# Two transformer layers on one core: self-attentions grouped ahead of cross-attentions

## The chip, the cores and the metric

One core of a Trainium2 chip runs the whole program. The metric is the time of one execution on the device in microseconds; the median of the runs before is 2204.52 (2201.14 to 2205.17).

## The reference

The input x is one sequence of 2048 tokens of width 256; all attention has 16 heads of 16. Two layers follow each other:

- **Layer 0** halves the sequence. Each half attends to itself; then each half's queries attend to the other half's keys and values; then each half goes through an MLP with GELU. Ahead of each of the three stands a layer norm with a shift and a scale, and behind it a gate; these come from a vector of two context rows.
- **Layer 1** is a decoder layer: self-attention over all 2048 tokens with a mask, layer norm; cross-attention to a context of 1601 rows, layer norm; an MLP with ReLU, layer norm.

```python
x0 = x0 + g_msa * mha(mod(ln(x0)))            # and x1 likewise
ox = attend(qx, ky, vy) @ proj; oy = attend(qy, kx, vx) @ proj
x  = x + g_mca * (ox | oy);  x = x + g_mlp * mlp(mod(ln(x)))
x = ln(x + mha(x, x, mask)); x = ln(x + mha(x, ctx)); x = ln(x + relu_mlp(x))
```

All is float32. The mask of the inputs leaves, for every query, the same 512 keys (the last quarter).

## The kernel before

**Stages.** Work goes by chunks of 512 tokens, 0 to 3. An attention of one chunk is four *units*, one for each group of four heads (`hg`). The stages are L0's self-attention (chunks 0, 1, 2, 3, 1024 keys), L0's cross-attention (2, 3, 0, 1; 1024 keys), L1's self-attention (512 keys, `p2`) and L1's cross-attention (1601 keys, `p3`). The program looks at the mask on the chip and takes the branch `fast` for a mask of the kind above; only this branch is changed and runs here.

**A unit's work.** A unit goes through its keys in tiles of 128, two *steps* to a tile, so it has 16 steps in L0, 8 in L1's self-attention and 26 in its cross-attention. A step multiplies keys with queries into two score banks (`s`, line 1476), and ScalarE takes their exponentials (line 1691, two instructions in a step). Each second step multiplies the probabilities of the tile before with the values (`pv`, line 1523).

**Maxima.** The softmax subtracts each row's maximum, which has to be known before the unit's first step. So while one unit runs, the maxima of the next are made: a *task* is two score matmuls of 512 keys (line 1497) and two reductions of VectorE (line 1774), with a rotation of three PSUM banks between them. A unit has 17 tasks in L0, 9 in L1's self-attention and 27 in its cross-attention (each counts one closing task). The closing task begins a chain: VectorE joins the parts, GpSimd splits the result into two bf16 halves (lines 2008 and 2010), TensorE transposes them (line 1554), VectorE copies, and a DMA on ScalarE's queue moves the rows into the query tile (`QS<-mr`). There they are two extra rows of the contraction, so that scores come out with the maximum taken off.

**Where the maxima fall.** `attention` (from line 756 on) gives unit k's tasks the steps between `opens[k-1]` and `opens[k]`:

```python
opens = [0] + [max(begin[k - 1] + 1, begin[k - 1] + size[k - 1] - LEAD) for k in range(1, total)]
```

They end LEAD steps ahead of the unit, but never before the unit ahead has begun. For a unit that follows one of 8 steps that bound holds with a LEAD of 9 and of 7. The tasks are spread evenly over those steps, so a cross unit behind a self unit has 27 tasks in 8 steps, three or four in each.

**Projections and the rest.** All other work (layer norms, projections of queries, keys and values, output projections, MLPs) are chains of small pieces with waits counted in steps. `work` is a queue of chains, each posted with the number of the unit by which it is due; the chain with the smallest due time that can start is taken. `ends_track` is a second such queue for the output and norm of layer 1; a chain that begins with a name as "sa2" can start when chunk 2's self-attention has been put out. `bg_step` lets each queue do one piece, once in a step, after the step's own matmuls. When the first maxima of a new chunk begin, `bg_until` makes up at once for all that is due by then.

**Queries and keys.** A projection's result is split into three bf16 parts by GpSimd, written to memory (`scr<-S`) and read back in another arrangement (`QS<-scr`, `KS<-scr`, six transfers for one chunk), all on SP's queue. The query tile has two slots, used in turn by the chunks in the order of the attentions. Rows for a slot in use are held; when the user's last unit has ended they are queued in `slow` with MOVE = 9 steps to wait, and certain pieces of side work (`flush_slow`) send them off at once.

**Order.** `order` in `fast` gives the sequence of chunk and stage; `post`, `post_sa` and `post_ca` post the chains that follow a chunk's attention. Before, the fourth self-attention (chunk 1) stands behind the first cross-attention (chunk 2): its input, chunk 1 after layer 0's MLP, comes last.

Of the kernel before, what the change touches and what calls it, by code (L numbers as in the profile page):

```python
# [27 lines left out]
VW = 288  # L28
QK = [f"L1_xattn_{p}_{k}" for p in ("sa", "ca") for k in ("qw", "kw", "qb", "kb")]

LEAD = 9
FIN = 2
MOVE = 9
SPLIT = (2, 3, 3)
# [24 lines left out]
def xattn_kernel(nc, I, out):  # L59
    ctx = ExitStack()  # L60
    with ctx:
# [145 lines left out]
        def now():  # L207
            return [("m_ready", n["m_ready"]), ("s_ready", n["s_ready"]), ("pv_done", n["pv_done"])]
# [115 lines left out]
        def q_steps(c, slot, bc, buf=0, quick=False):  # L324
            return do_qk(True, 512, 0, bc, 0, slot, f"q_in{slot}", None, buf, quick)

        def k_steps(col, cols, name, over, bc, buf=0, quick=False):
            return do_qk(False, cols, 256, bc + 2, col, 0, name, over, buf, quick)

        def v_steps(kt0, cols, key, over, woff=512, buf=0):  # L330
            nt = (cols + 127) // 128

            def tiles(t0):
                it = item("v")
                it.kt0, it.cols, it.woff, it.buf, it.over = kt0, cols, woff, buf, over
                it.t0, it.t1 = t0, min(nt, t0 + 2)
                xt_state(it)
                it.w, it.vb = n["wkv_in"], n["vb_in"]
                take_m(it)
                mark["xt_free", buf] = it.m_ready  # L340
                mark["wkv_free"] = it.m_ready
                it.done = up("v_done")
                give_m(it, ("v_done", it.done))
                mark["vb_free"] = mark["v", key] = it.done
            return [(1, lambda t0=t0: tiles(t0)) for t0 in range(0, nt, 2)]
# [361 lines left out]
        slow = []  # L707
# [76 lines left out]
        def attention(seq, first=True, beyond=(), beside=(), early=None, begun=(), held=None):  # L784


            every = list(seq) + list(beyond)

            def start(k, early=None):
                u = Unit(*every[k])  # L790
                made[k] = u
                return max_tasks(u, early)

            flush_later()
            made = {}
            total = len(every)
            if first:
                for j, task in enumerate(start(0, early)):
                    for f in task:
                        f()  # L800
                    fin_step()
                    if j % 3 == 1 and j // 3 < len(beside):
                        beside[j // 3]()
                fin_step(True)
            size = [2 * len(ph.kts(c)) for ph, c, _, _ in every]
            begin = [sum(size[:i]) for i in range(total)]
            opens = [0] + [max(begin[k - 1] + 1, begin[k - 1] + size[k - 1] - LEAD) for k in range(1, total)]
            k, left, m, step, lo = (1, list(begun), len(begun), 0, 0) if begun else (0, [], 0, 0, 0)
            span = opens[1]
            for i, (ph, c, qs, hg) in enumerate(seq):  # L810
                u = Unit(ph, c, qs, hg)
                fg = exp_steps(u, held)
                for f, after in fg[:-1]:
                    if not left and k + 1 < total and (k == 0 or step >= opens[k]):
                        k += 1
                        if every[k][3] == 0:
                            bg_until(unit0[0] + k)
                            flush_later()
                            flush_slow()
                            assert taken[every[k][2]]  # L820
                        left = start(k)
                        m = len(left)
                        lo = step
                        span = max(1, opens[k] - lo)
                    step += 1
                    now_ = []
                    if left:
                        want = m if step - lo >= span else -(-(step - lo) * m // span)
                        while m - len(left) < min(want, m):
                            now_.append(left.pop(0))  # L830
                    for task in now_[:-1]:
                        for g in task:
                            g()
                    for g in now_[-1][:1] if now_ else ():
                        g()
                    f()
                    for g in now_[-1][1:] if now_ else ():
                        g()
                    if after is not None:
                        after()  # L840
                    fin_step()
                    if side and step % 3 == 2:
                        side.pop(0)()
                    bg_step()
                if k == i + 1:
                    while left:
                        for g in left.pop(0):
                            g()
                    fin_step(True)

                def held(end=fg[-1], ph=ph, c=c, qs=qs, hg=hg):
                    if hg == 0:
                        flush_norms(1)
                    end()
                    if hg == 3:
                        taken[qs] = False
                        if qs in held_rows:
                            slow.append([MOVE, held_rows.pop(qs)])
                        ph.post(c, qs)
            unit0[0] += len(seq)  # L860
            if beyond:
                return left, held
            held()

        def ln_mod(c, g):
            return [(4, lambda: do_stats(c, 1e-6)), (7 if g == 0 else 3, lambda: do_xnorm(c)), (3, lambda: do_xt("mod", c, g))]

        def kv_l0(c, g, slot=None):
            over = mark.get("ks_over", []) + mark.get(("half_over", c // 2), [])
            return (ln_mod(c, g) + k_steps(512 * c, 512, f"k_in{c}", over, 4 * g) + v_steps(4 * c, 512, c, over)  # L870
                    + (q_steps(c, slot, 4 * g) if slot is not None else []))

        def q_l0(c, slot, g):
            return ln_mod(c, g) + q_steps(c, slot, 4 * g)
# [1 line left out]
        def x_q(c, slot, p, then=None):  # L876

            return ([(0, lambda: need_q(p)), (3, lambda: do_xt("x", c))] + q_steps(c, slot, 8 if p == "sa" else 12)
                    + ([(0, lambda: need_q(then))] if then else []))
# [213 lines left out]
        def fast():  # L1093
# [39 lines left out]
            def post(c, qs):  # L1133
                if c == 2:
                    work.post(25, out_l0(2, 1) + [(0, lambda: slow.append([6, lambda: gate_bias(2, I["L0_xattn_mlp_fc2_b"])]))])
                    work.post(28, mlp0(2))
                elif c == 3:
                    work.post(29, out_l0(3, 1))
                    work.post(31, mlp0(3))
                    work.post(32, sa_kv(now()))  # L1140
                    work.post(32, x_q(2, 0, "sa"))
                    work.post(36, x_q(3, 1, "sa"))
                    work.post(44, ctx_kv(0, 512, 4, now()))
                    work.post(44, ctx_kv(3, 512, 4, now()))
                elif c == 0:
                    work.post(33, out_l0(0, 1))
                    work.post(36, mlp0(0))
                    work.post(40, x_q(0, 0, "sa", "ca"))
                else:
                    work.post(36, out_l0(1, 1) + [(0, lambda: slow.append([6, l1_out_start]))], 0)  # L1150
                    work.post(44, ctx_kv(1, 512, 4, now()))
                    work.post(44, ctx_kv(2, 512, 4, now()))
                    work.post(44, [("sa2", lambda: None)] + x_q(2, 1, "ca", "sa"), 0)
                    work.post(48, x_q(1, 0, "sa", "ca"))
                    work.post(52, [("sa3", lambda: None)] + x_q(3, 1, "ca"))
                    work.post(56, [("sa0", lambda: None)] + x_q(0, 0, "ca"))
                    work.post(60, [("sa1", lambda: None)] + x_q(1, 1, "ca"))
                    work.post(47, mlp0(1) + [(0, lambda: slow.append([6, l1_mlp_start]))])

            def end_l1(due, c, p):  # L1160
                ends_track.post(due, out_l1(c, p), key=f"{p}{c}")

            def post_sa(c, qs):
                end_l1({2: 44, 3: 48, 0: 52, 1: 60}[c], c, "sa")

            def post_ca(c, qs):
                if c == 1:
# [6 lines left out]
            p1, p3 = phase_l0(1, post), phase_ca(512, 4, post_ca)  # L1174
            p2 = Phase(lambda c: (0, 512), lambda c: [("k", "k_insa"), ("k", "row_in")], lambda c: [(128 * i, i, 128) for i in range(4)],
                       lambda c: ["sa"], post_sa)
            order = [(p1, 2), (p1, 3), (p1, 0), (p1, 1), (p2, 2), (p2, 3), (p2, 0), (p3, 2),
                     (p2, 1), (p3, 3), (p3, 0), (p3, 1)]
            attention([(ph, c, i % 2, hg) for i, (ph, c) in enumerate(order) for hg in range(4)], first=False,
                      begun=begun, held=crossed)  # L1180
            at["tail"] = True
# [984 lines left out]
```

## Time and profile before

| | us |
|---|---|
| median of three runs | 2204.52 |
| the profiled execution | 2205.17 |
| its span, first to last instruction | 2203.3 |
| TensorE busy | 1991.3 (90%) |
| VectorE busy | 1539.9 (70%) |
| ScalarE busy | 1293.3 (59%) |
| GpSimd busy | 565.4 (26%) |
| mean granted clock of TensorE | 0.945 |

Engines are PE (TensorE; PEld its weight loads), DVE (VectorE), ACT (ScalarE), POOL (GpSimd) and SP (the queue of most DMAs; SPq and ACTq are issues of DMAs). A row of a window gives start and end, the length, each engine's busy time with its number of instructions, the granted clock as a share of 2.4 GHz, the mean share of the DMA engines that is busy, and GB/s. A row of a timeline gives start, length, engine, line, operation and operands, how many instructions it merges, and in brackets how long the engine was idle before it and what ended that. Layer 1 runs from 1131.8 us on.

### The profile page before, as it was taken

The numbers are of one execution on the slowest core, as the hardware profiler recorded it, in microseconds if no ns is written. First come the engines' busy times: TensorE is split into PE (matmuls) and PEld (weight loads), VectorE is DVE, ScalarE is ACT, GpSimd is POOL, SyncE is SP. The second block draws the span as 40 slices with busy tenths as digits, with TensorE's granted clock in tenths as the row PEclk, the third lists the DMA queues.
The fourth block names the chain that finished last, engine by engine and source line by source line (L and its number), as shares of the span: only waits on it lengthen the run. The fifth ranks groups of instructions, "written<-read, shape, count | busy, mean of one in ns | idle before, by whom it ended". The sixth has DMA issues, their size and how long they took to land. (4 is left out here: it accounts for less than half of the span.)

```text
span 2203.3 us, 33892 instructions
## 1 busy us (share of the span) xinstructions
PE 1991.3 (90%) x12890; PEld 769.1 (35%) x12890; DVE 1539.9 (70%) x2841; ACT 1293.3 (59%) x2406; POOL 565.4 (26%) x537
## 2 busy tenths in 40 slices
PE   5898998998979899998999988999899999999976
PEld 3333222332323343533533432332253334334315
DVE  5777797797857658476376557896847996896704
ACT  1155585566746676764775653678335874684670
POOL 1135775751123211032022332210204001102100
PEclk8699999999989999999999997999799999999988
DMA  6733423422243202035024422200211020000000
GB/s 155 154 86 87 128 83 83 106 59 49 64 89 77 62 6 55 20 73 121 4 62 102 92 61 73 59 21 14 42 40 37 4 50 3 14 17 4 13 16 12
DMA packets 97338, 126.67 MB, mean 57 GB/s; under 512 B 25325, under 2 KB 82014, under 8 KB 92046
## 3 DMA queue, kind: packets, MB, share of 16 engines
q1 hardware_dynamic: 94862, 123.89, 23.7%
q8 instruction: 103, 1.69, 0.3%
q10 hardware_dynamic: 2304, 0.53, 0.1%
q14 instruction: 69, 0.57, 0.1%
HBM read 89.95 MB, written 24.74 MB: 52 GB/s over the span
## 5 line engine op out<-in xcount | busy, mean ns | idle before, releaser
L1691 ACT ACTIVATE PT<-ps 128x512 f32<-128x512 f32 (+1 forms) x2112 | 1109.0, 601 | 700.1 <-PE ps L1476 696.2
L1774 DVE TENSOR_REDUCE mx<-ps 128x1 f32<-128x512 f32 x2048 | 1283.7, 681 | 263.8 <-PE ps L1497 261.1
L1497 PE MATMUL ps<-KS,QS 49*128 49x512 bf16 x2048 | 744.2, 399 | 124.1 <-DVE mx L1774 63.5
L1476 PE MATMUL ps<-QS,KS 51*128 51x512 bf16 (+3 forms) x4224 | 816.7, 388 | 11.3 <-DMA QS<-mr 11.0
L1523 PE MATMUL ps<-PT,Vt 128*32 128x512 f32 (+1 forms) x4224 | 584.3, 626 | 0.0
L1497 PEld LDWEIGHTS ps<-KS,QS 49*128 49x128 bf16 x2048 | 188.0, 95 | 734.1 <-DVE mx L1774 454.8
L1476 PEld LDWEIGHTS ps<-QS,KS 51*128 51x128 bf16 (+3 forms) x4224 | 235.8, 96 | 238.6 <-ACT PT L1691 64.8
L2008 POOL CAST nm<-nm 128x16 bf16<-128x16 f32 x64 | 12.7, 198 | 513.2 <-DVE nm L1787 513.1
L1523 PEld LDWEIGHTS ps<-PT,Vt 128*32 128x32 f32 (+1 forms) x4224 | 84.2, 109 | 150.2 <-issue 147.5
L1618 PE MATMUL ps<-XT,big 128*128 128x256 f32 x512 | 126.7, 398 | 3.5 <-ACT big L1747 2.6
L1630 PE MATMUL ps<-big 128*128 128x256 f32 x512 | 114.8, 382 | 1.6 <-DVE big L1909 1.6
L1618 PEld LDWEIGHTS ps<-XT,big 128*128 128x128 f32 x512 | 96.9, 196 | 42.5 <-ACT big L1747 18.0
L2027 POOL CAST S<-xn 128x1024 bf16<-128x1024 f32 (+1 forms) x26 | 26.2, 1009 | 331.7 <-issue 218.2
L1582 PE MATMUL ps<-XT,wA 128*128 128x512 f32 (+1 forms) x216 | 106.8, 620 | 2.5 <-issue 0.9
L1630 PEld LDWEIGHTS ps<-big 128*128 128x128 f32 x512 | 96.0, 190 | 23.5 <-DVE mx L1774 6.3
L2082 POOL TENSOR_SCALAR big<-big 128x512 bf16<-128x512 int32 x64 | 95.9, 1499 | 1.9 <-DMA big<-in_mask_1x1xSxS_ik 1.9
L2052 POOL TENSOR_TENSOR x<-x,xn 128x512 f32<-128x512 f32 x24 | 30.5, 1270 | 240.1 <-DVE xn L1876 240.0
L1606 PE MATMUL ps<-wP,OD 128*128 128x256 f32 x256 | 65.9, 416 | 18.9 <-DVE OD L1865 11.7
L1876 DVE TENSOR_TENSOR xn<-ps,G 128x512 f32<-128x512 f32 x24 | 16.6, 692 | 82.7 <-PE ps L1630 54.3
L2085 POOL TENSOR_TENSOR big<-big 128x512 bf16<-128x512 bf16 x60 | 69.3, 1155 | 5.0
L1747 ACT ACTIVATE big<-ps,colb 128x256 f32<-128x256 f32 x96 | 39.5, 472 | 50.4 <-PE ps L1618 50.1
L1880 DVE TENSOR_TENSOR x<-ps,x 128x512 f32<-128x512 f32 (+1 forms) x25 | 16.7, 669 | 72.2 <-PE ps L1630 50.4
(110 smaller groups left out, 1100.8 us busy)
## 6 DMA issues: line engine op xcount, KB each, us to landing
scr<-S SPq DMA_DIRECT2D x27, 768.0 KB, 3.7
big<-in_mask_1x1xSxS_ik SPq DMA_DIRECT2D x16, 1024.0 KB, 5.2
QS<-scr SPq DMA_DIRECT2D x32, 384.0 KB, 9.6
KS<-scr SPq DMA_DIRECT2D x24, 384.0 KB, 8.7
QS<-scr SPq DMA_DIRECT2D x32, 256.0 KB, 6.1
ON<-Oe SPq DMA_DIRECT2D x256, 32.0 KB, 1.9
OD<-scr_r SPq DMA_DIRECT2D x32, 256.0 KB
KS<-scr SPq DMA_DIRECT2D x24, 256.0 KB, 4.8
```

Of the source, the lines that this page charges most:

```text
L1476: z = eng.matmul(ps[0:w, it.bank[1 - j], :], KS[lo:hi, part, pr, col:col + w], QS[lo:hi, part, u.qs, pr, :], start=part == 0, stop=part == ...
L1497: return eng.matmul(mbank(it)[:, 0:w], QS[lo:lo + MR, 0, u.qs, pr, 128 * it.tq:128 * it.tq + 128], KS[lo:lo + MR, 0, pr, it.lo:it.hi], sta ...
L1523: z = eng.matmul(ps[32 * j:32 * j + 32, 7, :], Vt[0:w, vt, lo:lo + 32], PT[0:w, it.pt * 4 + j, :], start=it.i == 0, stop=it.i == len(u.kts ...
L1582: z = eng.matmul(mbank(it)[:, 0:it.cols], wA[:, a, lo:lo + 128], XT[it.buf][:, a, 0:it.cols], start=a == 0, stop=a == 1)
L1606: z = eng.matmul(mbank(it)[:, 256 * t:256 * t + 256], OD[:, a, lo:lo + 128], wP[:, a, :], start=a == 0, stop=a == 1)
L1618: z = eng.matmul(mbank(it)[:, 256 * i:256 * i + 256], w1[:, a, lo:lo + 128], XT[0][:, a, 256 * it.hf:256 * it.hf + 256], start=a == 0, sto ...
L1630: z = eng.matmul(mbank(it)[:, 256 * t:256 * t + 256], HT[:, hc, lo:lo + 128], w2[:, hc, :], start=hc == 0, stop=hc == 7)
L1691: eng.activation(PT[0:w, it.pt * 4 + 2 * it.pp + 1 - k, :], ps[0:w, it.bank[k], :], ACT.Exp, scale=0.25).then_inc(S["exp_done"], 1)
L1747: z = eng.activation(HT[:, hc, :], mbank(it)[:, 256 * i:256 * i + 256], ACT.Relu if it.relu else ACT.Gelu_apprx_tanh, bias=colb[:, it.bc + ...
L1774: eng.tensor_reduce(out=mx[:, u.b, c, it.i:it.i + 1], in_=mbank(it)[:, 0:it.hi - it.lo], axis=AX.X, op=ALU.max).then_inc(S["max_done"], 1)
L2082: eng.tensor_scalar(dst, src, 0.0, None, ALU.is_equal).then_inc(S["scan_acc"], 1)
L2085: eng.tensor_tensor(ac, ac, dst, ALU.add).then_inc(S["scan_acc"], 1)
```

## The change

- `order`: the four self-attentions first, then the four cross-attentions, each 2, 3, 0, 1. The query slots follow the place in the order, so chunk 1's self-attention and chunk 3's and 1's cross-attention use slot 1, the others slot 0.
- The chains are posted to suit: chunk 1's layer 0 MLP is due at unit 43 and its self-attention queries at 44, ahead of the context's keys and values, due at 48 instead of 44; cross-attention queries of chunk 2 follow at 48. The query weights change from self to cross once.
- In a step with more than two maximum tasks, `bg_step` is called once more, after all tasks but the last.
- In `kv_l0` the queries of a chunk come ahead of its keys and values. Only one call has queries: chunk 3 for L0's cross-attention.
- LEAD is 7 instead of 9, in all stages.

```diff
--- before.py
+++ after.py
@@ -28,7 +28,7 @@
 VW = 288
 QK = [f"L1_xattn_{p}_{k}" for p in ("sa", "ca") for k in ("qw", "kw", "qb", "kb")]
 
-LEAD = 9
+LEAD = 7
 FIN = 2
 MOVE = 9
 SPLIT = (2, 3, 3)
@@ -831,6 +831,8 @@
                     for task in now_[:-1]:
                         for g in task:
                             g()
+                        if len(now_) > 2:
+                            bg_step()
                     for g in now_[-1][:1] if now_ else ():
                         g()
                     f()
@@ -867,8 +869,8 @@
 
         def kv_l0(c, g, slot=None):
             over = mark.get("ks_over", []) + mark.get(("half_over", c // 2), [])
-            return (ln_mod(c, g) + k_steps(512 * c, 512, f"k_in{c}", over, 4 * g) + v_steps(4 * c, 512, c, over)
-                    + (q_steps(c, slot, 4 * g) if slot is not None else []))
+            return (ln_mod(c, g) + (q_steps(c, slot, 4 * g) if slot is not None else [])
+                    + k_steps(512 * c, 512, f"k_in{c}", over, 4 * g) + v_steps(4 * c, 512, c, over))
 
         def q_l0(c, slot, g):
             return ln_mod(c, g) + q_steps(c, slot, 4 * g)
@@ -1140,28 +1142,28 @@
                     work.post(32, sa_kv(now()))
                     work.post(32, x_q(2, 0, "sa"))
                     work.post(36, x_q(3, 1, "sa"))
-                    work.post(44, ctx_kv(0, 512, 4, now()))
-                    work.post(44, ctx_kv(3, 512, 4, now()))
+                    work.post(48, ctx_kv(0, 512, 4, now()))
+                    work.post(48, ctx_kv(3, 512, 4, now()))
                 elif c == 0:
                     work.post(33, out_l0(0, 1))
                     work.post(36, mlp0(0))
-                    work.post(40, x_q(0, 0, "sa", "ca"))
+                    work.post(40, x_q(0, 0, "sa"))
                 else:
                     work.post(36, out_l0(1, 1) + [(0, lambda: slow.append([6, l1_out_start]))], 0)
-                    work.post(44, ctx_kv(1, 512, 4, now()))
-                    work.post(44, ctx_kv(2, 512, 4, now()))
-                    work.post(44, [("sa2", lambda: None)] + x_q(2, 1, "ca", "sa"), 0)
-                    work.post(48, x_q(1, 0, "sa", "ca"))
+                    work.post(48, ctx_kv(1, 512, 4, now()))
+                    work.post(48, ctx_kv(2, 512, 4, now()))
+                    work.post(43, mlp0(1) + [(0, lambda: slow.append([6, l1_mlp_start]))])
+                    work.post(44, x_q(1, 1, "sa", "ca"))
+                    work.post(48, [("sa2", lambda: None)] + x_q(2, 0, "ca"), 0)
                     work.post(52, [("sa3", lambda: None)] + x_q(3, 1, "ca"))
                     work.post(56, [("sa0", lambda: None)] + x_q(0, 0, "ca"))
                     work.post(60, [("sa1", lambda: None)] + x_q(1, 1, "ca"))
-                    work.post(47, mlp0(1) + [(0, lambda: slow.append([6, l1_mlp_start]))])
 
             def end_l1(due, c, p):
                 ends_track.post(due, out_l1(c, p), key=f"{p}{c}")
 
             def post_sa(c, qs):
-                end_l1({2: 44, 3: 48, 0: 52, 1: 60}[c], c, "sa")
+                end_l1({2: 48, 3: 52, 0: 56, 1: 60}[c], c, "sa")
 
             def post_ca(c, qs):
                 if c == 1:
@@ -1174,8 +1176,8 @@
             p1, p3 = phase_l0(1, post), phase_ca(512, 4, post_ca)
             p2 = Phase(lambda c: (0, 512), lambda c: [("k", "k_insa"), ("k", "row_in")], lambda c: [(128 * i, i, 128) for i in range(4)],
                        lambda c: ["sa"], post_sa)
-            order = [(p1, 2), (p1, 3), (p1, 0), (p1, 1), (p2, 2), (p2, 3), (p2, 0), (p3, 2),
-                     (p2, 1), (p3, 3), (p3, 0), (p3, 1)]
+            order = [(p1, 2), (p1, 3), (p1, 0), (p1, 1), (p2, 2), (p2, 3), (p2, 0), (p2, 1),
+                     (p3, 2), (p3, 3), (p3, 0), (p3, 1)]
             attention([(ph, c, i % 2, hg) for i, (ph, c) in enumerate(order) for hg in range(4)], first=False,
                       begun=begun, held=crossed)
             at["tail"] = True
```

## Rows read from the trace of the kernel before

**Rows 1.** The page: span, and busy time of each engine.

```profile
span 2203.3 us, 33892 instructions
...
PE 1991.3 (90%) x12890; PEld 769.1 (35%) x12890; DVE 1539.9 (70%) x2841; ACT 1293.3 (59%) x2406; POOL 565.4 (26%) x537
```

**Rows 2.** The page's costliest groups: VectorE's row maxima.

```profile
L1774 DVE TENSOR_REDUCE mx<-ps 128x1 f32<-128x512 f32 x2048 | 1283.7, 681 | 263.8 <-PE ps L1497 261.1
```

**Rows 3.** Windows by unit: start:end, length, busy of each engine, clock, DMA.

```profile
core 0: us, PE busy (x) PEld busy (x) DVE busy (x) ACT busy (x) POOL busy (x), PEclk, DMA share, GB/s
1290.50:1311.40 20.90, 19.56 (x107) 6.50 (x107) 12.71 (x23) 11.04 (x21) 6.76 (x6) 1.00 0.24 68
1330.40:1373.90 43.50, 35.79 (x146) 9.89 (x140) 33.93 (x66) 10.55 (x19) 7.69 (x8) 0.73 0.17 58
1373.90:1386.90 13.00, 12.39 (x87) 3.33 (x86) 10.85 (x21) 9.04 (x17) 5.31 (x5) 0.87 0.23 74
1386.90:1432.10 45.20, 40.48 (x303) 13.98 (x300) 38.75 (x75) 28.62 (x55) 11.28 (x9) 1.00 0.25 51
1432.10:1469.30 37.20, 36.90 (x285) 11.34 (x285) 32.60 (x57) 28.21 (x55) 6.76 (x6) 1.00 0.08 27
1469.30:1500.20 30.90, 30.90 (x257) 8.89 (x255) 24.59 (x42) 27.08 (x53) 0.42 (x2) 1.00 0.03 7
1500.20:1530.10 29.90, 29.81 (x237) 7.83 (x238) 15.85 (x27) 27.06 (x54) 0.83 (x4) 1.00 0.05 14
1530.10:1540.80 10.70, 10.56 (x85) 3.09 (x83) 10.46 (x19) 8.80 (x17) 0.01 (x1) 1.00 0.08 18
1540.80:1556.10 15.30, 14.29 (x97) 5.58 (x93) 11.71 (x21) 9.02 (x18) 5.34 (x6) 1.00 0.37 92
1556.10:1597.60 41.50, 33.96 (x138) 8.56 (x138) 34.06 (x66) 9.82 (x18) 6.33 (x6) 0.63 0.15 25
1727.20:1760.10 32.90, 32.72 (x276) 10.03 (x273) 31.56 (x55) 27.32 (x53) 0.42 (x2) 1.00 0.02 6
1793.10:1833.30 40.20, 37.93 (x291) 12.78 (x287) 35.90 (x70) 27.59 (x53) 10.30 (x9) 1.00 0.33 65
1833.30:1901.20 67.90, 63.94 (x413) 33.95 (x413) 39.95 (x78) 31.52 (x63) 9.89 (x9) 1.00 0.03 11
```

**Rows 4.** Groups by line, 1558 to 1597.6 alone: busy, mean, idle before.

```profile
L1774 DVE TENSOR_REDUCE mx<-ps 128x1 f32<-128x512 f32 x48 | 29.4, 679 | 5.9 <-PE ps L1497 5.9
```

**Rows 5.** Timeline of TensorE at its waits: start, length, [idle before <-releaser].

```profile
357.15 0.61 PE L1476 MATMUL ps<-QS,KS 51*128 51x512 bf16 x2 [4.98 <-DMA QS<-mr]
...
525.11 0.61 PE L1497 MATMUL ps<-KS,QS 49*128 49x512 bf16 x2 [7.80 <-issue]
...
643.07 0.61 PE L1497 MATMUL ps<-KS,QS 49*128 49x512 bf16 x2 [11.94 <-DMA QS<-scr]
...
729.40 0.61 PE L1476 MATMUL ps<-QS,KS 51*128 51x512 bf16 x2 [4.11 <-DMA QS<-mr]
...
1160.82 0.61 PE L1497 MATMUL ps<-KS,QS 49*128 49x512 bf16 x2 [2.33 <-DMA QS<-scr]
...
1317.72 0.26 PE L1554 MATMUL ps<-identB,nm 128*32 128x128 bf16 x1 [3.30 <-POOL nm L2010]
...
1558.01 0.25 PE L1546 MATMUL ps<-KS,QS 49*128 49x65 bf16 x5 [2.04 <-DMA QS<-scr]
```

**Rows 6.** Timeline of DMA issues (SPq, ACTq), and TensorE's first scores after one.

```profile
618.41 0.37 SPq L1286 DMA_DIRECT2D scr<-S  x1
...
631.38 0.37 SPq L1286 DMA_DIRECT2D scr<-S  x1
636.72 2.65 SPq L1286 DMA_DIRECT2D QS<-scr  x6
...
1533.27 0.52 ACTq L1286 DMA_DIRECT2D QS<-mr  x1
...
1540.10 0.39 PE L1476 MATMUL ps<-QS,KS 51*128 51x512 bf16 x2
```

## The prediction

> **What bounds the kernel now.** I read the busy shares first: TensorE is busy for 1991 of 2203 us, VectorE for 1540 [rows 1]. The program is bound by TensorE's in-order queue, and a gain has to come from the 212 us in which TensorE idles, or from matmuls run at the low clock. The costliest group off TensorE is the row maxima on VectorE, 2048 reductions of 681 ns [rows 2]. Then I read the span by units (one unit is four heads of one chunk; its end is found by counting the exponentials, two in each step), because the ratio of maxima to scores differs from stage to stage.
>
> A full cross-attention unit (26 steps) takes 32.9 us with TensorE at 32.7 and VectorE at 31.6: nearly level, some 1.27 us a step. A plain self-attention unit (8 steps) takes 10.7 us, also level. Two stretches are not level. Where the unit ahead of a cross-attention is a self-attention one, all 27 maximum tasks of the cross unit must go into 8 steps: 43.5 us at 1330.4 and 41.5 us at 1556.1, with VectorE busy for 34 us, TensorE's granted clock 0.73 and 0.63, and ScalarE at a quarter [rows 3]. I call these the bursts. In the second, the 48 reductions alone are 29.4 us, and VectorE still waits 5.9 us for matmuls that run at the low level [rows 4]. And where the unit ahead of a self-attention is a cross one, it's the reverse: 42 and 27 instructions on VectorE instead of 55, and the units end only 2.0 and 3.0 us sooner (30.9, 29.9), for TensorE sets the pace there [rows 3]. So each change of kind between attentions wastes VectorE first and then waits for it. The order of before has two such pairs: S2 S3 S0 X2 S1 X3 X0 X1 (S self, X cross, by chunk).
>
> Last, the timeline at TensorE's longest waits. The largest in mid-program is 11.94 us at 643.07, for query rows (QS<-scr) [rows 5].
>
> **The order, S2 S3 S0 S1 X2 X3 X0 X1.** One burst and one thin stretch go; the burst that stays moves from S0 to S1.
> First the stretch from 1131.8 to 1386.9 (S2, S3, S0). Its side work is the same set as before (output of chunk 1, its MLP, two context blocks, four query projections), in another order. Its burst becomes a plain unit: 43.5 to 10.7, so -32.8; the unit after it, 13.0 to 10.7, so -2.3 [rows 3]. The query projection of chunk 3 lay inside that burst and now costs: the unit from 1290.5 held two projections less one transpose in 20.9 us, (20.9 - 10.7) / 2 is about 5.1, with the transpose 5.6. Sum -29.5.
> Then 1386.9 to 1793.1, 406.2 us. It becomes S1 with its burst: 10.7, 15.3 (with an output projection), 43.5, 13.0, together 82.5; X2 with what X2's first units hold now: 45.2, 37.2, then 32.9 twice, 148.2; X3 with what the X0 of before holds, output and MLP of the chunk before: 40.2, 67.9, 32.9, 32.9, 173.9 [rows 3]. Sum 404.6, so -1.6. From 1793.1 on nothing moves. In the burst of S1 lies the query projection of chunk 0, as that of chunk 3 did before; so 43.5 and not 41.5.
> Order: -31.1. Bounds: the whole burst and no projection lost (-36), or half the burst kept in other waits (-15).
>
> **Side steps inside heavy steps.** The extra step acts only where over two tasks fall into a step, which is in the eight burst steps alone. There the queue holds one layer norm and chunk 0's query projection (8 transposes, then two pairs of matmuls); they come some two steps earlier, and would fall into the burst without it too. Taken at nothing; at worst the 5.6 us that it would cost outside, at best -3 from a TensorE that gets more work and a higher clock.
> The trace shows the reason for doubt: the reductions in the burst wait for matmuls queued behind other work [rows 4]. The Trainium skill ("TensorE: Matmul & The Clock Gate", Part 3, The mechanism) says that matmuls start and end strictly in program order, only weight loads being pulled ahead. By that rule a projection put in front of a maximum holds VectorE up for its whole length; if all of it showed, the result would be some 5 us later, 2168.
>
> **Queries ahead of keys.** It touches the last chunk of the first layer's second round. Before, the key rows left for memory at 618.41 and the queries at 631.38; the load back was issued at 636.72 and the maxima of the next chunk, ready at 631.1, waited until 643.07 [rows 5, 6]. With the queries first they take about the keys' time: out at 618, and with the same 11.7 us from there to the matmul, in place at 630. The two steps of the later maxima add some more room. So the whole 11.94 goes, and about 2 us of matmuls at the low clock after it; -13.9 (bounds -6, as far as the three megabytes of MLP weights and keys get in the way, and -15). What is late next is the key block, which nothing needs for two chunks.
>
> **Maxima 7 steps ahead, not 9.** In self-attention units nothing changes (eight steps, the bound is the start of the unit ahead). There the moved row (QS<-mr) is issued at 1533.27 and used at 1540.10, 6.8 us, without a wait [rows 6]. The other units have seven steps after the issue and get five, 5 x 1.27 = 6.4 us at least, so quiet hand-overs stay free. Not free are those at which the next query rows are loaded in the same step: waits of 4.98 at 357.15 and 4.11 at 729.40 [rows 5] grow by two steps each, +5.1; some like them that just held, +1.5. Against it, the wait of 7.80 at 525.11 begins two steps later, -2.5. Together +4.1 (bounds -4 and +12).
>
> **Smaller edits.** Self and cross weights alternate no longer: two query and two output weight loads fewer, all beside other work, nothing. The 3.30 us wait at 1317.72 (GpSimd's split of the maxima behind a normalization, whose data came behind six query loads pushed ahead by a projection) goes, -3.3. On the other side: chunk 1's MLP now ends in the very step in which S2 ends, and it flushes the delayed query loads ahead of S2's output moves on SP's queue; and its statistics follow the output projection by 4 steps instead of 30, with GpSimd's additions between: +2 together (0 to 6). The places where new queries are loaded six steps ahead of their maxima stay: 2.33 at 1160.82 and 2.04 at 1558.01 [rows 5] have successors of that size.
>
> **Sum.** -31.1 - 13.9 + 4.1 - 1.3 = -42.2. The profiled execution took 2205.2 (span 2203.3 and 1.9 around it), next to a median of 2204.5; the forecast is 2163.
>
> **Rivals.** First, late query rows: S1's and X2's rows can be moved only 10 steps after the slot's last user ends, six steps ahead of the maxima. If both places wait as long as 643.07 did, with the low clock after it, 2 x 14 = 28 us come back: 2191. For it, the two waits of 2 us at just this distance; against, that the loads had other work beside them both times, and have it again (an output projection at each).
> Second, VectorE becomes the bound: the 41 instructions that the thin units lacked go into full units where it is busy for 31.6 of 32.9. If all 41 x 0.65 = 27 us came on the path, 2190. Against: the full units of 32.9 used above hold them already.
> Third, slower: the shorter lead. If the moved row comes late at the hand-overs in the first layer's two rounds where mask, context or query loads fill the queues, each costs some 5 us and 2 of low clock. From six such hand-overs on, 6 x 7 = 42, nothing is left; at eight the time is 2219. For it, the two waits that exist; against, that quiet hand-overs were never late, even at 6.8 us.
> That the extra step finds nothing to do is 5.6 us at most and lies inside the forecast.
>
> **Chances.** Forecast 0.70 (own range 2148 to 2178), late rows 0.10, VectorE 0.09, short lead 0.07, the rest unknown. The range of 2146 to 2193 takes in the first two rivals. Both end faster than before; of the forecast's and their weight I put 0.86 on faster by over 0.2% (about what can be told from no change here), 0.06 on the same, 0.08 on slower.
>
> **What would show it.** Right: one burst only, in S1, of 40 to 45 us with VectorE at some 34; no thin stretch between cross and self; no wait near 640; a span of some 226 us from S2's start to S0's end. Wrong: QS<-scr waits of over 5 us ahead of S1 or X2, QS<-mr waits at more than four hand-overs, X units above 33 us without side work, or a burst of over 50 us.

## The result, and the profile after

| | before | after |
|---|---|---|
| median of 20 runs, us | 2205.8 (2200.6 to 2213.7) | 2197.0 (2184.8 to 2213.8) |
| ratio to before, 95% interval | | 0.9966 (0.9950 to 0.9981) |
| the profiled execution, us | 2205.2 | 2213.8 |

By the ratio the change gains 0.34% (0.19 to 0.50), 7.5 us. The forecast was 42 us, and the time lies outside its range of 2146 to 2193. The profiled execution of after is the longest of its twenty, so the two traces are compared here by stretches, never by their ends. Below, A, R, S and X stand for L0's self-attention, L0's cross-attention, L1's self-attention and L1's cross-attention; A2.0 is unit 0 of chunk 2 in A. Line numbers of after are two higher than those of before.

The page of after: span and engines [rows 1], and TensorE's score matmuls with the idle time ahead of them.

```profile
span 2211.9 us, 33881 instructions
...
PE 1987.0 (90%) x12890; PEld 774.5 (35%) x12890; DVE 1542.5 (70%) x2841; ACT 1292.8 (58%) x2406; POOL 565.4 (26%) x537
...
L1478 PE MATMUL ps<-QS,KS 51*128 51x512 bf16 (+3 forms) x4224 | 817.5, 388 | 39.1 <-DMA QS<-mr 38.7
```

The same work, and no engine is busier by as much as 1%; but TensorE now idles 38.7 us for the moved maxima rows (`QS<-mr`), and in before it was 11.0. The windows of after that answer to [rows 3]: S2's start to S0's end, the burst in S1, X2.0, a plain cross unit, X3.1.

```profile
core 0: us, PE busy (x) PEld busy (x) DVE busy (x) ACT busy (x) POOL busy (x), PEclk, DMA share, GB/s
1159.70:1387.30 227.60, 206.57 (x1272) 84.97 (x1270) 148.46 (x281) 137.13 (x245) 71.76 (x70) 0.99 0.39 89
1414.00:1462.00 48.00, 40.15 (x155) 10.66 (x157) 35.14 (x68) 10.43 (x20) 12.66 (x10) 0.64 0.17 39
1473.80:1515.60 41.80, 38.79 (x299) 13.64 (x295) 36.55 (x71) 28.27 (x55) 11.29 (x9) 1.00 0.27 55
1552.80:1585.70 32.90, 32.71 (x277) 10.02 (x275) 31.58 (x55) 27.33 (x54) 0.42 (x2) 1.00 0.02 6
1657.50:1729.60 72.10, 65.56 (x413) 33.96 (x413) 40.13 (x78) 31.50 (x62) 9.87 (x9) 0.98 0.03 10
```

The order does what was forecast: one burst only, 227.6 us for the stretch forecast at 226, full cross units of 32.9. What is new are units of 72.1 where 67.9 was expected, and the waits in the timeline of TensorE, which answer to [rows 5]:

```profile
287.31 0.61 PE L1478 MATMUL ps<-QS,KS 51*128 51x512 bf16 x2 [6.27 <-DMA QS<-mr]
...
383.90 1.04 PE L1478 MATMUL ps<-QS,KS 51*128 51x512 bf16 x4 [6.88 <-DMA QS<-mr]
...
647.67 3.78 PE L1584 MATMUL ps<-XT,wA 128*128 128x512 f32 x4 [3.87 <-ACT xn L1731]
...
753.96 1.04 PE L1478 MATMUL ps<-QS,KS 51*128 51x512 bf16 x4 [5.03 <-DMA QS<-mr]
888.35 1.04 PE L1478 MATMUL ps<-QS,KS 51*128 51x512 bf16 x4 [5.57 <-DMA QS<-mr]
...
1720.50 0.22 PE L1556 MATMUL ps<-identB,nm 128*32 128x128 bf16 x1 [2.79 <-POOL nm L2012]
```

The wait of 11.94 at 643.07 is gone, and one of 3.87 for another reason stands at its place. Moved rows are late at the ends of A1.0, A2.0, R3.0 and R0.0, 23.8 us together. Those are the hand-overs at which the query rows of a coming chunk are loaded 2 to 4 us ahead of the moved row. (At A3.2 and R1.0 they are loaded 12 and 13 us ahead of it, and nothing waits.) Of the other 15 us, 9.4 lie ahead of the very first step, and 3.23 and 2.32 at the ends of A0.2 and S3.3, where the row is issued some 4 and 5 us after the first of six loads of keys. At A0.2:

```profile
198.64 3.82 SPq L1288 DMA_DIRECT2D KS<-scr  x6
203.07 0.52 ACTq L1288 DMA_DIRECT2D QS<-mr  x1
...
212.62 1.03 PE L1478 MATMUL ps<-QS,KS 51*128 51x512 bf16 x4 [3.23 <-DMA QS<-mr]
```

### The profile page after: what moved, and what is told of

Same layout as the page of the kernel before. It is cut to its first block and busy times, and to the rows that moved or that the text cites. A ratio compares the mean times of both kernels' runs of the same rounds, so it can differ in the third digit from the quotient of the medians.

```text
span 2211.9 us, 33881 instructions
## 1 busy us (share of the span) xinstructions
PE 1987.0 (90%) x12890; PEld 774.5 (35%) x12890; DVE 1542.5 (70%) x2841; ACT 1292.8 (58%) x2406; POOL 565.4 (26%) x537
## 3 DMA queue, kind: packets, MB, share of 16 engines
q1 hardware_dynamic: 93774, 122.84, 23.8%
## 5 line engine op out<-in xcount | busy, mean ns | idle before, releaser
L1478 PE MATMUL ps<-QS,KS 51*128 51x512 bf16 (+3 forms) x4224 | 817.5, 388 | 39.1 <-DMA QS<-mr 38.7
L1499 PE MATMUL ps<-KS,QS 49*128 49x512 bf16 x2048 | 735.5, 395 | 99.8 <-DVE mx L1776 57.0
L2045 POOL TENSOR_TENSOR OD<-ON,OD 128x1024 f32<-128x1024 f32 x15 | 35.4, 2360 | 127.2 <-DMA OD<-scr_r 127.2
```

What stands on the lines that cost most here:

```text
L1478: z = eng.matmul(ps[0:w, it.bank[1 - j], :], KS[lo:hi, part, pr, col:col + w], QS[lo:hi, part, u.qs, pr, :], start=part == 0, stop=part == ...
L1499: return eng.matmul(mbank(it)[:, 0:w], QS[lo:lo + MR, 0, u.qs, pr, 128 * it.tq:128 * it.tq + 128], KS[lo:lo + MR, 0, pr, it.lo:it.hi], sta ...
```

## The experiments

Ratios are to the kernel before, run beside each kernel on the same chip.

**The parts one by one.** `after_lead9` is the change with one line put back:

```diff
-LEAD = 7
+LEAD = 9
```

> The changed kernel with only LEAD put back to 9. Theory A (the shorter lead eats the gain: in the trace of the changed kernel the moved maxima rows, QS<-mr, are late at nine hand-overs, 3 to 7 us each, and GpSimd's split of them is late in three cross-attention units): some 20 to 30 us faster than the changed kernel, 2167 to 2177, the waits for QS<-mr back at two or three places. Theory B (the lead costs about the 4 us of the forecast, and the rest of the gain was lost in the burst, behind the queries put first, and in a start that varies): 2190 to 2196.

Measured: 0.9867 (0.9848 to 0.9885), 2171.8 us. `before_lead7` is the other way round, LEAD 7 alone on the kernel before.

> The kernel before with only LEAD set to 7. Theory A: 20 to 30 us slower than before, 2226 to 2236, with waits for QS<-mr at the hand-overs of the first layer beside which query rows are loaded. Theory B: some 4 us slower, 2208 to 2212.

Measured: 1.0082 (1.0068 to 1.0096), 2221.0 us. Both agree: the shorter lead costs 18 us alone and 22 (17 to 27) on top of the rest (0.9966 less 0.9867). TensorE's waits for moved rows (total, times, longest), whole program, in before:

```profile
PE ps L1476 <- DMA QS<-mr: 11.0, 4, 5.0
```

The same row of `before_lead7`:

```profile
PE ps L1476 <- DMA QS<-mr: 26.5, 6, 7.0
```

Of after:

```profile
PE ps L1478 <- DMA QS<-mr: 38.7, 7, 9.4
```

And of `after_lead9`:

```profile
PE ps L1478 <- DMA QS<-mr: 10.7, 5, 5.9
```

The first two differ by 15.5, the other two by 28.0 (of which 8.9 lie ahead of the very first step, where the two programs do the same). That is most of the 18 and 22. The late rows of after are seven in this view, and not the nine of the expectation.

`order_only` has the hunks of `order`, `post` and `post_sa` alone.

> The kernel before with the new order and its posts only: LEAD 9, keys ahead of queries, no extra side step. Theory A (the order is worth what the forecast said, less 4 us of a longer burst and the like): 25 to 31 us faster than before, 2175 to 2181, one burst of 43 to 48 us in chunk 1's self-attention, S2's start to S0's end about 227 us. Theory B (the order itself gives less, because what it saves in layer 1 comes back as late rows or longer cross units): 2188 to 2196.

Measured: 0.9881 (0.9863 to 0.9899), 26 us faster. In its trace S2's start to S0's end takes 226.9 us, and the burst 45.8. Theory A. (With the order go the prediction's smaller edits.)

`qfirst_only` has the hunk of `kv_l0` alone.

> The kernel before with only the queries of chunk 3 put ahead of its keys and values. Forecast: the wait of 11.94 us near 640 goes with 2 us of low clock, about 14 us faster, 2192. Rival: the key projection now waits behind the split of the queries (a wait of 3.87 us in the changed kernel) and takes about 5 back: 2197 to 2199.

Measured: 0.9984 (0.9963 to 1.0005): 3.5 us, and it may be nothing. The 11.94 us wait is gone here too. A second term had failed.

`after_noextra` and `order_qfirst` leave out the extra `bg_step`, with LEAD 7 and with LEAD 9.

> The changed kernel (LEAD 7) with only the extra side step in heavy steps taken out. With LEAD 7 no step of the first layer has more than two maximum tasks, so the extra step acts in the eight steps of the burst alone. Forecast: worth nothing, 2197 (0.9966 of before), the burst 48.0 us with it becomes 45 to 46 without. Rival (it helps by more than the forecast's bound of 3 us): 2202 or more.

> LEAD 9, new order, queries first, without the extra side step in heavy steps. Forecast: the extra step is worth nothing, 2172. Rival (it puts query projections in front of the maxima in the burst, which took 47.3 us with it and 45.8 without): 1 to 2 us faster, 2170. Other rival (it helps): 2174 to 2177.

Measured: 0.9965 (0.9948 to 0.9983), the same as with it, as forecast; but the two intervals can't tell apart what is worth under 5 us. In the diff the call stands inside the loop over the tasks, so it comes after each task but the last, two or three times in a heavy step and not once. The burst of `after_noextra`, with columns as above:

```profile
1398.30:1443.30 45.00, 38.20 (x149) 9.99 (x150) 34.46 (x67) 10.54 (x19) 8.00 (x8) 0.66 0.12 21
```

It is 3.0 us shorter than the 48.0 of after. GpSimd works 8.00 us in it and not 12.66: the split of a projection lies in the burst only with the extra step, and without it in the next unit, which is no longer for it (11.3 us, next to 11.8). With LEAD 9, 0.9897 (0.9876 to 0.9919) next to 0.9867. These intervals overlap. There the step acts in A0.0 too, whose 17 tasks fall into 7 steps, so what it is worth at LEAD 9 stays open.

**Why the moved row is late.** First I only set the delay of held query rows in the first layer:

```diff
-                            slow.append([MOVE, held_rows.pop(qs)])
+                            slow.append([13 if len(ph.kts(c)) == 8 else MOVE, held_rows.pop(qs)])
```

> The changed kernel (LEAD 7), but in the first layer the held query rows wait 13 steps and not 9 after the slot's last user. Theory A (collision: with 16 steps to a unit and LEAD 7 the maxima of the next unit end in the ninth step, just where the six query loads of MOVE = 9 are issued; the moved row, some 4 us behind them, shares the DMA engines with 1.5 MB): the waits for QS<-mr behind such loads go (some 278, 374, 745 and 879 us in the earlier trace), 10 to 20 us faster than the changed kernel, 2177 to 2187. Theory B (two steps less are two steps less, and the loads don't matter): 2193 to 2200.

> LEAD 9 with the same later query loads. Theory A: the two waits for QS<-mr that LEAD 9 leaves (5.86 and 2.60 us) go as well, 2171.8 less 8 is about 2164. Theory B: no difference from 2171.8; or slower, if the loads now come late for the next chunk's maxima.

Measured: 0.9973 (0.9952 to 0.9994) with LEAD 7, nothing gained, as theory B said; 0.9826 (0.9801 to 0.9850) with LEAD 9, some 9 us (2 to 16), the size that theory A named. The traces show why they disagree. The edit moves the four loads in the program from step 11 of a unit to step 13 (counted from 0), but SP isn't bound to the steps of TensorE: in after it issues them at steps 8 to 10, some 0.1 us after the transfer ahead of them on its queue. With LEAD 7 only the load in A1.0 came later, from step 8 to step 11, because the load of a mask block now stood ahead of it, which SP couldn't issue before; there the moved row is issued as well, and that wait fell to 3.82. The other three stayed 1.9 to 4.3 us ahead of the row, with waits of 5.12, 4.70 and 4.41. With LEAD 9 the loads in A1.0 and R3.0 moved behind the row, which goes at step 9, and R3.0's wait went; A2.0's stayed, 5.43. So theory A is borne out at one of its two places; R3.0 and R3.1 are 4.5 us shorter together, and the rest of the 9 us isn't explained. The next kernel makes SP wait for the row:

```diff
-                it.over = [mark[k] for k in [("qs_free", slot)] if k in mark] if q else over
+                it.over = ([mark[k] for k in [("qs_free", slot)] if k in mark]
+                           + ([("m_in", n["m_in"])] if bcol < 8 and n["m_in"] else [])) if q else over
```

> The changed kernel (LEAD 7), but in the first layer the loads of query rows on SP's queue also wait until the last moved maxima row issued ahead of them in the program has landed. (Setting the loads to 13 steps shifted only the one at A1.0 in the trace, from step 8 to step 11, which is just the moved row's step; at the other three hand-overs SP ran ahead and the loads stayed at steps 8 and 9.) Theory A (the row is late because it shares the DMA engines with the 1.5 MB issued 3 to 4 us before it): the waits of 5 to 7 us for QS<-mr at the four hand-overs A1.0, A2.0, R3.0 and R0.0 go, 15 to 22 us faster than the changed kernel, 2175 to 2182. Theory B (two steps less are simply too short for the chain from the last maximum to the row): 2193 to 2200.

> The same with LEAD 9. Theory A: the two waits that LEAD 9 leaves (5.86 us at A2.0, 2.6 to 4.3 at R3.0) go: some 8 us faster than LEAD 9 alone, about 2164. Theory B: 2172.

Measured: 0.9830 (0.9796 to 0.9864) with LEAD 7, where after had 0.9966: 30 us (22 to 38), more than theory A asked for. With LEAD 9, 0.9778 (0.9743 to 0.9814) next to 0.9867, 20 us (11 to 28) where 8 were expected. The timeline at the same hand-over, A2.0, shows the mechanism. After:

```profile
367.17 3.50 SPq L1288 DMA_DIRECT2D QS<-scr  x6
370.69 0.52 ACTq L1288 DMA_DIRECT2D QS<-mr  x1
371.23 0.52 ACTq L1288 DMA_DIRECT2D QS<-mr  x1
...
383.89 0.13 PEld L1478 LDWEIGHTS ps<-QS,KS 51*128 51x128 bf16 x4 [7.18 <-DMA QS<-mr]
```

`after_rowfirst`:

```profile
353.44 0.52 ACTq L1289 DMA_DIRECT2D QS<-mr  x1
353.99 0.52 ACTq L1289 DMA_DIRECT2D QS<-mr  x1
356.11 2.65 SPq L1289 DMA_DIRECT2D QS<-scr  x6
```

In the first the row follows six loads (two each of 384, 256 and 128 KB) and TensorE gets it 13.2 us after its issue. In the second the loads, which wait for the row, are issued 2.7 us after it, so by then it has landed. Same lead; only the place of the loads differs. The DMA engines in the 13.5 us from the loads on, in after (queue: packets, MB, share of 16 engines):

```profile
q1 hardware_dynamic: 502, 2.57, 95.6%
q8 instruction: 1, 0.02, 0.9%
q10 hardware_dynamic: 12, 0.00, 0.2%
```

The last queue is ScalarE's: while SP's queue fills the engines, 12 packets of the row go through; up to 384.5, when TensorE has the row, there are 36. The 2.57 MB hold a block of the mask too, issued 0.5 us ahead of the loads. In `after_rowfirst` that block is issued 4.0 us ahead of the row, and the row isn't late, so the mask alone doesn't do it. TensorE's waits for moved rows in `after_rowfirst`, whole program:

```profile
PE ps L1479 <- DMA QS<-mr: 9.5, 3, 4.7
```

Of these 4.7 lie ahead of the first step, and the other two, 3.28 and 1.51, are those at A0.2 and S3.3 behind the loads of keys, which the edit doesn't hold back. The four waits of 23.8 us are gone. The rest of the 30 us shows in the units behind them. A2.1, R3.1 and R0.1 in after:

```profile
385.00:425.80 40.80, 37.53 (x212) 15.97 (x213) 27.51 (x53) 19.60 (x37) 25.05 (x22) 0.90 0.11 35
755.10:797.40 42.30, 38.25 (x225) 18.17 (x225) 26.25 (x49) 29.77 (x50) 8.04 (x9) 0.92 0.06 10
889.50:930.70 41.20, 37.91 (x225) 18.49 (x225) 25.22 (x49) 29.74 (x50) 6.72 (x8) 0.93 0.02 5
```

And in `after_rowfirst`:

```profile
360.10:398.90 38.80, 35.20 (x213) 14.12 (x213) 28.16 (x54) 19.51 (x37) 25.01 (x22) 0.96 0.26 61
719.30:760.00 40.70, 36.65 (x225) 16.80 (x224) 26.60 (x50) 29.70 (x49) 8.21 (x9) 0.96 0.23 53
845.70:884.20 38.50, 35.22 (x225) 16.68 (x224) 25.57 (x50) 29.72 (x49) 6.72 (x8) 1.00 0.15 27
```

With the same work and a granted clock of 0.96 to 1.00 in place of 0.90 to 0.93 they take 6.3 us less. With LEAD 9 it is the same: the waits at A2.0 and R3.0 that went are 8.5 us, and A2.1 and R3.1 are 7.0 shorter. A late row costs more than its wait.

The other way is more room, LEAD 11:

> The changed kernel with LEAD 11. Theory A (the row needs some 10 us behind the loads, and each two steps of lead give 2.6): the waits at A2.0 and R3.0 shrink to 0 to 3 us, some 4 to 8 us faster than LEAD 9, 2164 to 2168, unless the maxima that now start two steps earlier wait for query rows longer (one place each in the first layer's second round, 2 to 3 us). Rival (the lead has its best value at 9 for another reason, the balance of VectorE): 2172 to 2180.

Measured: 0.9758 (0.9724 to 0.9791), better than expected; of the waits for moved rows 2.1 us are left:

```profile
PE ps L1478 <- DMA QS<-mr: 2.1, 2, 1.9
```

But its trace shows that LEAD 11 changes the place too. At A2.0:

```profile
333.92 0.52 ACTq L1288 DMA_DIRECT2D QS<-mr  x1
...
336.17 3.45 SPq L1288 DMA_DIRECT2D QS<-scr  x6
```

At all four hand-overs the row now goes 1.5 to 2.9 us ahead of the loads, as in `after_rowfirst`. What room alone is worth behind the loads, no run here shows.

**Why queries first gave so little.** GpSimd's split, ScalarE's copy of the next projection and TensorE, in `qfirst_only`:

```profile
619.95 1.04 POOL L2027 CAST S<-xn 128x1024 bf16<-128x1024 f32 x1 [10.79 <-issue]
...
624.37 2.12 POOL L2036 TENSOR_TENSOR S<-xn,S 128x1024 bf16<-128x1024 f32 x1
626.58 0.69 ACT L1729 ACTIVATE xn<-ps,colb 128x512 f32<-128x512 f32 x1 [5.88 <-POOL S L2036]
...
627.32 3.78 PE L1582 MATMUL ps<-XT,wA 128*128 128x512 f32 x4 [3.86 <-ACT xn L1729]
```

Query and key projections write the same tile `xn`. Before, the value projection lay between them (keys, values, queries). With queries, keys, values, the keys' copy waits 5.88 us for the split and TensorE 3.86 for the copy; the matmuls after it take 3.78 us for four where four took 1.98. R2.2 ends 9.9 us sooner than before (36.3 against 46.2), and R2.1 takes 6.2 longer (45.9 against 39.7); that leaves 3.7, about what was measured. The remedy is values between. The first try moved them for every call of `kv_l0`:

```diff
-                    + k_steps(512 * c, 512, f"k_in{c}", over, 4 * g) + v_steps(4 * c, 512, c, over))
+                    + v_steps(4 * c, 512, c, over) + k_steps(512 * c, 512, f"k_in{c}", over, 4 * g))
```

> LEAD 9 and the rest of the change, but chunk 3's projections in the order queries, values, keys. Theory A (queries first is worth less than forecast because the keys now follow directly on the queries, and their result waits for the tile that GpSimd's split of the queries still reads: 3.87 us, with some 2.4 us of low clock; before, the value projection lay between): the values between them hide the split, the 6 us come back, 2166. Theory B (the loss in that unit is the DMA queue or the clock alone): no difference from 2172.

> The kernel before with only chunk 3's projections put in the order queries, values, keys, next to queries, keys, values alone, which gave 0.9984 (0.9963 to 1.0005). Theory A (queries first is worth its 11.94 us, but keys behind them wait for the split and take 6 us back): about 10 us faster than before, 2192, ratio 0.9955, no wait of 3.87 us ahead of the key projection. Theory B (the freed wait is worth only 3 us because the clock or the maxima behind it take the rest): 2200 to 2203.

> The changed kernel with LEAD 11 and the order queries, values, keys. Theory A: 4 to 6 us below LEAD 11 alone (0.9758 of before), ratio 0.973 to 0.974, about 2145. Theory B: no difference, 2150.

Measured: 0.9869 (0.9845 to 0.9893), 0.9992 (0.9965 to 1.0020), 0.9754 (0.9728 to 0.9780), each the same as without. By these theory A had fallen. But the edit also puts the values ahead of the keys in the five other calls, most of which run in A: in the trace of `before_qvk` A is 13.2 us longer (490.3 against 477.1), while the two units with chunk 3's projections, R2.1 and R2.2, are 12.6 shorter (73.3 against 85.9). (How much of the 13.2 is the edit's, one execution doesn't show: A took 484 in `qfirst_only`, with its program unchanged.) So the order was kept to chunk 3, the one call with queries:

```diff
+            q = q_steps(c, slot, 4 * g) if slot is not None else []
+            kk, vv = k_steps(512 * c, 512, f"k_in{c}", over, 4 * g), v_steps(4 * c, 512, c, over)
+            return ln_mod(c, g) + (q + vv + kk if q else kk + vv)
```

> The kernel before with chunk 3's projections alone in the order queries, values, keys (the earlier run put the values first in the first round of layer 0 as well, where its execution was 13 us longer in the first self-attention while the two units with the projections were 12.6 us shorter). Theory A (the 12.6 us are real and the first round hid them): 2193, ratio 0.9935 to 0.9955. Theory B (what is gained there is given back elsewhere in every run): 2200 to 2204, ratio 0.998 to 1.

Measured: 0.9934 (0.9912 to 0.9956), 14.6 us (10 to 19), theory A and the size of the forecast. The windows of the two units in `qfirst_only`, with columns as above:

```profile
590.10:636.00 45.90, 39.67 (x211) 14.35 (x209) 26.40 (x52) 20.17 (x37) 18.15 (x16) 0.89 0.39 101
636.00:672.30 36.30, 33.75 (x205) 12.47 (x205) 26.40 (x55) 19.61 (x36) 10.49 (x10) 0.95 0.44 84
```

And in `before_q3vk`:

```profile
585.30:625.10 39.80, 37.34 (x215) 14.71 (x213) 26.72 (x54) 20.21 (x37) 14.33 (x13) 0.96 0.28 91
625.10:661.70 36.60, 35.00 (x200) 11.58 (x199) 26.29 (x53) 19.50 (x37) 14.37 (x12) 0.91 0.60 112
```

They explain 5.8 of the 11 us between the two, and 9.5 of the 14.6 to the kernel before; the rest lies in other stretches of these single executions and isn't settled.

**Together.** `best` is LEAD 9, rows first and values between in every call; `lead11_qvk_row` has LEAD 11 in place of 9, and `lead11_q3vk_row` also keeps the new order of projections to chunk 3.

> LEAD 9, the loads behind the moved row, and chunk 3's projections in the order queries, values, keys (its trace showed the unit with the projections at 38.4 us instead of 45.9, but its median no gain). If both add: 2158 to 2164; if only the loads count: 2164.

> The same, with the loads of query rows also kept behind the moved row. If room is what counts and LEAD 11 already gives it, the two aren't worth more together: the same as without, 2145. If the loads cost beyond the waits, 2140.

> The fastest combination with the same restriction: LEAD 11, new order, chunk 3 queries, values, keys, loads behind the moved row. Theory A: 2142 to 2146, ratio 0.971 to 0.974. Theory B: as LEAD 11 alone, 2150, ratio 0.975 to 0.976.

Measured: 0.9785 (0.9752 to 0.9817), 0.9753 (0.9726 to 0.9780) and 0.9704 (0.9678 to 0.9730). Holding the loads adds nothing to LEAD 11 (0.9754 without), where the row goes first in any case. The last is 2140.2 us, 65 faster than before, and the fastest kernel here. Its page:

```profile
span 2136.8 us, 33887 instructions
...
PE 1959.8 (92%) x12890; PEld 760.1 (36%) x12890; DVE 1541.7 (72%) x2841; ACT 1290.1 (60%) x2406; POOL 566.3 (27%) x537
```

## Why the prediction was wrong

| step | forecast, us | alone, us (95%) |
|---|---|---|
| order, with the smaller edits | -32.4 | -26 (-30 to -22) |
| extra side step | 0 | 0 (-5 to +5; 0.9965 without, 0.9966 with) |
| queries ahead of keys | -13.9 | -3.5 (-8.2 to +1.1) |
| maxima 7 steps ahead | +4.1 | +18 (+15 to +21), +22 on top of the rest |

The single effects add up to -11.6 and the change gave -7.5; about the difference between 22 and 18.

**Order: right, by its own steps.** S2's start to S0's end was 227.6 where 226 was forecast, and the thin cross units became full ones of 32.9. Part of the miss of some 6 us is the burst, 45.8 in `order_only` and 48.0 in after where 43.5 was taken.

**The lead: the step that failed most.** I took the room of a moved row from a quiet hand-over, 6.8 us [rows 6], let only the two waits in sight grow, by two steps each, and gave 1.5 us to all that just held. So the term stood at +4.1, and it was +18 alone. Two errors lie in that. First, there were four hand-overs with query loads just beside the row and not two. The timeline of before shows R0.0, with a wait of 0.32 us:

```profile
849.02 3.03 SPq L1286 DMA_DIRECT2D QS<-scr  x6
849.25 0.52 ACTq L1286 DMA_DIRECT2D QS<-mr  x1
...
858.38 0.61 PE L1476 MATMUL ps<-QS,KS 51*128 51x512 bf16 x4 [0.32 <-DMA QS<-mr]
```

This row took 9.1 us and was just in time; it looked free and had no room. The price should have been the row's flight beside loads less the room that is left: the two late ones took 13.8 us (343.36 to 357.15) and 13.0 (716.45 to 729.40), and five steps are 6.4 us. That is 7 us at each of these two. At R0.0 it is 2.7, and at A1.0, where the row was used without a wait 8.4 us after its issue, at most 2; up to 7 at both if the loads go first. Less the 9.1 paid already, that makes +8 to +19. The four waits came to 20.8 us in `before_lead7` and 23.8 in after, where before had 9.4. Second, the loads don't move with the maxima. In before they and the row were issued nearly together; two steps later the row stands behind all six. The third rival named this mechanism, its places and its price of 5 us and 2 of low clock, and I gave it 0.07; its sign, `QS<-mr` waits at more than four hand-overs, is what the trace shows. "Quiet hand-overs were never late" was true and beside the point.

**A smaller part of the lead, not foreseen,** is in layer 1: the maxima's split on GpSimd now falls behind the layer norm's work, 2.79 us of wait in X3.1, X0.1 and X1.1, which take 72.1 us each where `after_lead9` has 67.9. The new order adds one such unit, since X3.1 of before has no such work beside it; X3.0 and the like are 1.4 us shorter. What the lead was forecast to give is there but small: the wait of 7.80 at 525.11 became 6.00, and R1.1 takes 6.0 us less (38.5 against 44.5; 38.5 in `before_lead7` too).

**Queries ahead of keys: the mechanism right, its price incomplete.** The 11.94 went, as said. I asked what is late next among transfers ("the key block, which nothing needs") and not who writes the same tile next: the key projection, directly behind the queries, took back some 6 us in R2.1. With values between, the run gives the forecast's 14.

**The other rivals.** Late query rows: ahead of S1's maxima TensorE waits 1.52 us and ahead of X2's 2.21, no more than at such places before (2.33 and 2.04). VectorE as the bound: full cross units stayed at 32.9.

**The extra step.** The Trainium skill ("TensorE: Matmul & The Clock Gate", Part 3, The mechanism) says that matmuls start and end strictly in program order. From that rule the prediction had worked out up to 5 us. The burst agrees in its sign (48.0 us with the step, 45.0 without); the medians, equal within 5 us, neither show it nor rule it out. That the chunk's projection "would fall into the burst without it too" was not so for its split, as the time of GpSimd shows.

## What to carry to other kernels

A latency that a schedule allows for is that of the busiest moment, so look for every place where the same small transfer flies beside large ones and read its room there, also where no wait shows yet: a hand-over that is just in time has no room to give. Where a small transfer on the critical path and bulk loads meet, let the bulk loads wait for the small one; a later place in the program need not be enough, for here SP ran ahead at three places of four. When two producers are swapped, look for the tile that both write: what lay between them may have given the reader of the first its time.

## What the runs showed of the hardware

A moved row (two transfers of 4 KB) took at most 2.7 us where the query loads were held back, and 11.4 to 13.2 us, until TensorE had it, behind six loads of together 1.5 MB on another queue, though it was issued on a queue of its own. And executions of one kernel differ by about 1%. Some of that shows in layer 0's first round: with A's program unchanged, A took 477 us in the profiled execution of before and 484 in that of `qfirst_only`; the first exponential came at 84.0 in before and at 95.3 in after, 9.4 us of it a wait for the first moved row. So edits worth under 1% were read from the intervals, not from single traces.
